# Block 0 normalised on VectorE, modulation rows behind the projections, loads on two queues, and other moves ahead of the first attention step

### What does this kernel compute?

```python
mod = (silu(c) @ wmod).reshape(2, 6, 1, 128)
sa, ca, ga, sb, cb, gb = ...
h = layernorm(x) * (1 + ca) + sa
# inside the attention part, on h:
y = conv3(h) @ w_pw.T ; h = h + y            # "pointwise" with its taps
q, k, v = split(h @ w_qkv.T)                 # 16 heads of 8
q_phi, k_phi = elu(rope(q)) + 1, elu(rope(k)) + 1
num = q_phi . cumsum(k_phi x v) ; den = q_phi . cumsum(k_phi)
attn = (num / (den + 1e-6)) @ w_o.T
...
x = x + ga * attention_part(h)
h = layernorm(x) * (1 + cb) + sb
x = x + gb * routed_experts(h)
```

### What does the change do?

VectorE normalises block 0 (`first_xhat`, from mean and reciprocal root) where ScalarE did; GpSimd leaves out block 0's shift. The full modulation rows (`modulation_rows`) move on TensorE behind the four projections and on ScalarE behind the first features. The loads are issued on the queues of SyncE and ScalarE, with a semaphore for each. ScalarE normalises block 1 behind the projections' evictions; its transposes move behind the prefix sums of tile 0, and its evictions ahead of the loop. VectorE's wide product of tile 0 (`attend_wide(0)`) moves ahead of the wait for the exponentials. In place of 7 constant products at the start there are 36, 7 and 8 on an operand set by VectorE (`sparks`), and 10 more `warm` products in step 0. The load of the Exp table moves to behind the first Silu.

```diff
@@ -137,6 +137,7 @@
         shift = [sb(f"shift{i}", [P, TILES]) for i in range(2)]
         mhalf = sb("mhalf", [P, BT])
         zero = wuh[:, 0:2, :].bitcast(F32).rearrange("p e f -> p (e f)")
+        spark = sb("spark", [P, 3 * P], BF16)
         scT = sb("scT", [P, 2])
         scb = sb("scb", [P, 2, P])
         modT = sb("modT", [P, 2, 2])
@@ -176,7 +177,10 @@
 
         L = lambda n: [sem(f"{n}_{i}") for i in range(NBLK)]
         x_in = L("x_in")
-        small_in, mod_in, proj_in, w2_in, wd_in = (sem(n) for n in ("small_in", "mod_in", "proj_in", "w2_in", "wd_in"))
+        small_in, const_in, mask_in, mod_in, mod_rest_in, point_in, proj_in, w2_in, wd_in = (
+            sem(n) for n in ("small_in", "const_in", "mask_in", "mod_in", "mod_rest_in", "point_in", "proj_in", "w2_in",
+                             "wd_in"))
+        spark_ready, first_rstd = sem("spark_ready"), sem("first_rstd")
         wst_in = [sem(f"wst_in_{i}") for i in range(3)]
         w_high, w_split = sem("w_high"), sem("w_split")
         zero_ready, zeroed = sem("zero_ready"), sem("zeroed")
@@ -309,12 +313,10 @@
             xv = x.rearrange("b (t p) d -> p (b t) d", p=P)
             ov = out.rearrange("b (t p) d -> p (b t) d", p=P)
             sp.dma_start(tiles(x_sb, 0), tiles(xv, 0)).then_inc(x_in[0], 16)
-            sp.dma_start(s_sb[:], small).then_inc(small_in, 16)
-            sp.dma_start(c_sb[:], const).then_inc(small_in, 16)
-            sp.dma_start(cm_sb[:], cmask).then_inc(small_in, 16)
-            sp.dma_start(wmod_sb[:], wmod).then_inc(mod_in, 16)
+            sp.dma_start(c_sb[:], const).then_inc(const_in, 16)
+            sp.dma_start(proj_sb[:, P:6 * P], proj[:, P:6 * P]).then_inc(proj_in, 16)
             sp.dma_start(tiles(x_sb, 1), tiles(xv, 1)).then_inc(x_in[1], 16)
-            sp.dma_start(proj_sb[:], proj).then_inc(proj_in, 16)
+            sp.dma_start(wmod_sb[:, 2 * D:MOD * D], wmod[:, 2 * D:MOD * D]).then_inc(mod_rest_in, 16)
             sp.dma_start(wst[:], w1).then_inc(wst_in[0], 16)
             for b in range(2, NBLK):
                 sp.dma_start(tiles(x_sb, b), tiles(xv, b)).then_inc(x_in[b], 16)
@@ -430,7 +432,9 @@
                     for t in range(t0 + j0, t0 + min(n, j1)):
                         scatter(k, t, firsts_in if k == 0 else seconds_in[q])
 
-            inv_std(0, 0)
+            pool.wait_ge(var_ready[0], 1)
+            pool.wait_ge(pool_step, step(g.tensor_scalar(tiles(ve[0], 0), tiles(mv[0], 0)[:, :, 1], LN_EPS, None, ALU.add)))
+            g.tensor_tensor(tiles(rstd[0], 0), tiles(ve[0], 0), mhalf[:], ALU.pow).then_inc(first_rstd, 1)
             inv_std(0, 1)
             for s in range(STEPS):
                 b, f = divmod(s, BT)
@@ -477,11 +481,16 @@
         def _(act):
             a_ = nc.scalar
 
-            act.wait_ge(small_in, 48)
+            a_.dma_start(s_sb[:], small).then_inc(small_in, 16)
+            a_.dma_start(proj_sb[:, 0:P], proj[:, 0:P]).then_inc(point_in, 16)
+            a_.dma_start(wmod_sb[:, 0:2 * D], wmod[:, 0:2 * D]).then_inc(mod_in, 16)
+            a_.dma_start(cm_sb[:], cmask).then_inc(mask_in, 16)
+            act.wait_ge(small_in, 16)
             a_.activation(scT[:], s_sb[:, S_C:S_C + 2], ACT.Silu).then_inc(sc_ready, 1)
+            a_.preload_act_table(ACT.Exp)
 
             def normalise(i, blk, src, dst, done):
-                act.wait_ge(rstd_ready[i], blk + 1)
+                act.wait_ge(rstd_ready[i], blk + i)
                 for j in range(BT):
                     t = BT * blk + j
                     last = a_.activation(dst[:, j, :], src[:, t, :], ACT.Identity, bias=shift[i][:, t:t + 1],
@@ -505,8 +514,7 @@
                 a_.activation(up_weights(k)[0][:, k % E1, :], wst[:, k % E1, :], ACT.Copy).then_inc(w_high, 1)
 
             def xhat(blk):
-                if blk >= 1:
-                    act.wait_ge(hT_ps, blk)
+                act.wait_ge(hT_ps, blk)
                 normalise(0, blk, x_sb, xh, xh_ready)
 
             def xhat2(blk):
@@ -630,12 +638,8 @@
                 act.wait_ge(route_shift, q + 1)
                 a_.activation(group(h3r, q)[:, :, D + 2], gt_[:, 0:n], ACT.Tanh, scale=0.5).then_inc(route_exp, 1)
 
-            xhat(0)
             hT_evac(0)
-            xhat(1)
-            a_.preload_act_table(ACT.Exp)
             x1_evac(0)
-            modulation_rows()
             qkv_evac(0)
             qkv_evac(1)
             act.wait_ge(rot0_ready, 1)
@@ -643,9 +647,13 @@
             a_.activation(qk[:, 0], phi[:, 0, 0], ACT.Relu).then_inc(exp0_ready, 1)
             qkv_evac(2)
             qkv_evac(3)
+            xhat(1)
             act.wait_ge(rot_ready, 1)
             a_.activation(rot_b[:, 1:], phi[:, 0, 1:], ACT.Exp)
             a_.activation(qk[:, 1:], phi[:, 0, 1:], ACT.Relu).then_inc(exp_ready, 1)
+            hT_evac(1)
+            qT_evac(0)
+            modulation_rows()
             for s in range(STEPS):
                 b, f = divmod(s, BT)
                 e = s - LAG
@@ -664,10 +672,11 @@
                         attT_evac(s - 1)
 
                 if f == 0:
-                    if live(b + 1):
+                    if b >= 1 and live(b + 1):
                         hT_evac(b + 1)
                     silus(0)
-                    query(s)
+                    if b >= 1:
+                        query(s)
                     if live(b - 2):
                         gwT_evac(b - 2)
                     attended(s)
@@ -751,6 +760,7 @@
             def after(k=None):
                 dve.wait_ge(dve_step, n[0] if k is None else k)
 
+            v.memset(spark[:], 1.0).then_inc(spark_ready, 1)
             v.memset(hT[:, :, 0:2], 0.0).then_inc(pads_ready, 1)
 
             statistics = []
@@ -766,10 +776,20 @@
                     last = v.bn_aggr(tiles(mv[i], blk)[:, j, :], st[:, j, :])
                 last.then_inc(var_ready[i], 1)
 
-            def modulation():
+            def first_xhat():
+
+                dve.wait_ge(first_rstd, 1)
+                for j in range(BT):
+                    last = v.tensor_scalar(xh[:, j, :], x_sb[:, j, :], mv[0][:, j, 0:1], rstd[0][:, j:j + 1],
+                                           ALU.subtract, ALU.mult)
+                last.then_inc(xh_ready, 1)
+
+            def modulation_inputs():
                 dve.wait_ge(sc_ready, 1)
                 v.tensor_copy(scb[:], scT[:, :, None].broadcast_to([P, 2, P])).then_inc(scb_ready, 1)
                 v.tensor_scalar(hbg[:], s_sb[:, S_BG:S_BG + 1], 0.5, None, ALU.mult)
+
+            def modulation():
                 dve.wait_ge(mod_ps, 1)
                 v.tensor_copy(modT[:, 0, :], ps[:, B_D, 0:2])
                 v.tensor_scalar(modT[:, 1, :], ps[:, B_D, 2:4], 1.0, None, ALU.add).then_inc(mod_ready, 1)
@@ -799,7 +819,9 @@
 
             def tap_weights():
 
-                dve.wait_ge(proj_in, 16)
+                dve.wait_ge(small_in, 16)
+                dve.wait_ge(const_in, 16)
+                dve.wait_ge(point_in, 16)
                 for k in range(2):
                     v.tensor_scalar(taps[:, k, :], proj_sb[:, 0:P], s_sb[:, S_DW + k:S_DW + k + 1], None, ALU.mult)
                 v.scalar_tensor_tensor(taps[:, 2, :], proj_sb[:, 0:P], s_sb[:, S_DW + 2:S_DW + 3], ident,
@@ -853,6 +875,7 @@
                 step(rotated(0, 1, BT))
                 after()
                 v.tensor_tensor(phi[:, 0, 1:], phi[:, 0, 1:], rot_b[:, 1:], ALU.add).then_inc(rot_ready, 1)
+                attend_wide(0)
                 dve.wait_ge(exp_ready, 1)
                 v.scalar_tensor_tensor(phi[:, 0, 1:], rot_b[:, 1:], 1.0, qk[:, 1:], ALU.min, ALU.add) \
                     .then_inc(phi_ready, 1)
@@ -880,16 +903,20 @@
                 o_ = kv[:, t % 2, :].rearrange("p (m h d) -> p m h d", m=DH, h=HEADS)
                 v.tensor_tensor(o_, k_, v_, ALU.mult).then_inc(kv_ready, 1)
 
-            def attend(t):
-
-                j, first, lastt = t % BT, t % TPB == 0, t % TPB == TPB - 1
-                q_ = phi[:, t // BT % 2, j, 0:D]
+            def attend_wide(t):
+
+                q_ = phi[:, t // BT % 2, t % BT, 0:D]
                 dve.wait_ge(cum_ps, t + 1)
                 if t >= 1:
                     dve.wait_ge(att_ready, t)
                 v.tensor_tensor(qp[:, 0:DH * D].rearrange("p (m c) -> p m c", m=DH),
                                 ps[:, B_KV:B_KV + 2, :].rearrange("p b (m c) -> p (b m) c", m=4),
                                 q_[:, None, :].broadcast_to([P, DH, D]), ALU.mult).then_inc(cum_read, 1)
+
+            def attend_rest(t):
+
+                j, first, lastt = t % BT, t % TPB == 0, t % TPB == TPB - 1
+                q_ = phi[:, t // BT % 2, j, 0:D]
                 dve.wait_ge(tail_ps, t + 1)
                 a = step(v.tensor_tensor(qp[:, DH * D:CH], ps[:, B_M, 0:D], q_, ALU.mult))
                 if not lastt:
@@ -1127,9 +1154,10 @@
                 dve.wait_ge(back_i_ready, e + 1)
 
             ln1(0)
-            dve.wait_ge(small_in, 48)
```

(31 more changed lines are left out.)

### What did one profiled run look like?

One profiled execution on the slowest core, in us unless ns is written; L12 is line 12 of the kernel. 1 busy time (PEld: TensorE's weight loads), 2 busy tenths in 40 slices (PEclk: granted clock), 3 DMA queues, 4 the chain that ended last, 5 costly groups with the idle time before them and its releaser, 6 DMA issues.

```text
span 344.3 us, 5173 instructions
## 1 busy us (share of the span) xinstructions
PE 284.6 (83%) x1738; PEld 223.5 (65%) x1738; DVE 220.7 (64%) x708; ACT 146.8 (43%) x281; POOL 125.2 (36%) x147
## 2 busy tenths in 40 slices
PE   1888778879599899989899889999828799999900
PEld 1454444456567688658678679889826598999900
DVE  2269999994658886599856474454882636455305
ACT  3543362447825347342644463746000455433200
POOL 4102391192200203411102156245768425555730
PEclk9999999998899999999999999999956899999985
DMA  7996003000120000000000001001011312311138
GB/s 233 406 382 249 3 1 122 2 0 0 26 99 0 0 2 1 3 1 0 2 2 0 1 18 47 2 17 50 31 41 55 107 59 69 98 43 40 53 128 269
DMA packets 11913, 22.88 MB, mean 66 GB/s; under 512 B 1904, under 2 KB 6128, under 8 KB 11248
## 3 DMA queue, kind: packets, MB, share of 16 engines
q1 hardware_dynamic: 9264, 17.26, 14.5%
q0 software_dynamic: 2048, 4.25, 3.7%
q10 hardware_dynamic: 576, 1.05, 0.8%
HBM read 13.02 MB, written 9.54 MB: 66 GB/s over the span
## 4 chain that ended last, share of the span: by engine, by line
PE 50%; DVE 18%; ACT 8%; issue 8%; POOL 7%; DMA 5%; SPq 1%; POOLq 0%; ACTq 0%; DVEq 0%
PE ps L1274 47%; POOL line L420 3%; DVE qp L890 2%; DVE nd L902 2%; DMA wide<-chosen 2%; DMA proj_sb<-in_proj 2%; POOL rstd L389 2%; ACT xm L487 1%; DVE kv L881 1%; DVE phi L863 1%; ACT hid L618 1%; DVE st L763 1%; POOL phi L417 1%; PE ps L1597 1%; DMA phi<-line 1%
## 5 line engine op out<-in xcount | busy, mean ns | idle before, releaser
L1274 PE MATMUL ps<-w_sb,hid 128*128 128x128 f32 x448 | 53.5, 278 | 0.6 <-DVE acc L981 0.6
L1274 PEld LDWEIGHTS ps<-w_sb,hid 128*128 128x128 f32 x448 | 52.4, 194 | 1.7 <-DVE acc L981 0.8
L618 ACT ACTIVATE hid<-ps,s_sb 128x512 f32<-128x512 f32 x56 | 37.5, 685 | 21.1 <-PE ps L1274 20.5
L1274 PE MATMUL ps<-h2h,w1h 128*128 128x512 f32 x80 | 36.2, 452 | 4.6 <-ACT hid L618 4.3
L420 POOL DMA_INDIRECT line<-h3r,dest_i x32 | 31.4, 982 | 15.9 <-issue 8.5
L1274 PE MATMUL ps<-kv,c_sb 128*128 128x512 f32 x64 | 32.1, 626 | 2.2 <-DVE qp L890 2.1
L1274 PE MATMUL ps<-h2h,w1l 128*128 128x512 f32 x80 | 32.0, 400 | 0.0
L1274 PE MATMUL ps<-h2l,w1h 128*128 128x512 f32 x80 | 31.8, 398 | 0.0
L1274 PEld LDWEIGHTS ps<-wd_sb,hid 128*128 128x128 f32 x256 | 29.7, 192 | 0.9 <-ACT hid L293 0.2
L1274 PE MATMUL ps<-wd_sb,hid 128*128 128x128 f32 x256 | 30.0, 275 | 0.0
L890 DVE TENSOR_TENSOR qp<-ps,phi 128x1024 f32<-128x1024 f32 x16 | 19.5, 1218 | 16.3 <-PE ps L1274 16.3
(11 more groups left out here) (213 smaller groups left out, 565.0 us busy)
## 6 DMA issues: line engine op xcount, KB each, us to landing
line<-wuh SPq DMA_DIRECT2D x8, 262.0 KB, 13.5
phi<-line SPq DMA_DIRECT2D x8, 262.0 KB, 2.7
wd_sb<-in_w_down SPq DMA_DIRECT2D x1, 2048.0 KB, 12.3
chosen<-wuh SPq DMA_DIRECT2D x4, 512.0 KB, 11.9
wst<-in_w_up SPq DMA_DIRECT2D x2, 1024.0 KB, 5.1
x_sb<-in_x SPq DMA_DIRECT2D x4, 256.0 KB, 6.2
wst<-in_w SPq DMA_DIRECT2D x1, 1024.0 KB, 7.3
w_sb<-in_w SPq DMA_DIRECT2D x1, 1024.0 KB, 10.0
```

The costliest lines, as they stand in the source:

```text
L618: a_.activation(hidden(e, u % FC), ps[:, B_UP[u % 2], :], ACT.Silu, bias=s_sb[:, c:c + 1]).then_inc(hid_ready, 1)
L1274: return m.matmul(o, l, r, start=start, stop=stop)
```

### How fast was the old version?

| what | value |
|---|---|
| median of 3 runs | 344.59 us (343.26 to 349.27) |
| profiled execution: its own time, its span | 346.08 us, 344.3 us |
| PE busy, share of span | 284.6 us, 83% |
| DVE / ACT / POOL busy | 220.7 / 146.8 / 125.2 us |
| mean granted TensorE clock | 0.948 of full speed |
| chain that ended last, by engine | PE 50%, DVE 18%, ACT 8%, issue 8%, POOL 7%, DMA 5% |

### What did the forecast say?

Until about 33 us a chain of small tasks waiting on other engines bounds the kernel; from 60 us TensorE is nearly always busy. Gains of 3.7 and 0.2 us gave 344.6 - 3.9 = 340.7 us, between 336.5 and 343.5.

### Faster or slower?

Change in run time: -1.4%.

The changed kernel takes 340.27 us (median of 12; 339.19 to 343.02) beside 345.37 us for the kernel before in the same comparison: a ratio of 0.9861, 95% interval 0.9833 to 0.9888, or 4.8 us less by the ratio, faster but within 2%. A second comparison of the unchanged pair gave 341.4 beside 345.24 us, 0.9882 (0.9850 to 0.9914), or 4.1 us. The forecast was 340.7 us.

A forecast was written before the change was run, and what follows sets the result against it.

The forecast's parts named there:

- the gain lies in an earlier prologue and shifts everything behind it: Whole kernel: a prologue ending earlier moves all unchanged later stages, from 344.6 to 340.7 us; faster by under 2% given 0.81.
- the sum of 3.9 us: Up to block 0's features: 3.7 us from an earlier projections start plus 0.2 us at ScalarE's first eviction.
- the stretch behind them, counted at nothing: From block 0's features to tile 1's wide product (27.22 to 33.17 us before): length kept, no gain counted.
- block 0's projections start 3.7 us earlier, near 12.9 us: Prologue on TensorE: projections start near 12.9 instead of 16.66 us, the convolution starting near 9.6 instead of 12.60.
- VectorE's faster normalisation: Block 0's start: four VectorE operations under 1.0 us, rows ready near 7.5 instead of 8.73 us, transposes and eviction ending near 9.6.
- where ScalarE loaded a table (0.6 was forecast): Between block 0's convolution and projections: of TensorE's 1.31 us wait for ScalarE, about 0.6 us of table load goes.
- The further 0.2 us that were counted for ScalarE's first eviction of the projections: Block 0's projections: 0.2 us gained because ScalarE no longer copies modulation rows ahead of the first eviction.
- the modulation rows hold up the convolution: TensorE's prologue: the rows, 2.69 us ahead of the convolution, no longer stand there, so it starts near 9.6 us.
- its case for a slower end: Early products' pattern leaves the clock low through some 23 us of dense TensorE work, costing 11 us: about 352 us; slower 0.03.
- the end of the 36: TensorE's start: 36 constant products from about 0.9 us end between 5.6 and 9.4, likely near 7.5 us.
- the wide product moved ahead gives nothing: Behind block 0's features: 1.2 us leaves VectorE's path, counted at nothing because TensorE's transpose, block 1's convolution and prefix sums decide.
- the clock behind the prologue would not decide: Dense TensorE work: clock expected to stay high as before and later stages to shift unchanged; a slower kernel given 0.03.

### Why was the prediction right in its time, and where its steps were wrong?

The main cause: a chain of waits from the first load to tile 1's attention sets when everything behind it runs, and the change shortens it by 3.9 us in the first pair of traces: 2.5 us up to block 0's features, 1.1 us by VectorE's wide product of tile 0, moved into a wait, and 0.2 us by a small VectorE product that no longer meets GpSimd's work. From about 40 to 72 us of the span every stage of the changed kernel is 3.88 us earlier than before. The later stages pass that on roughly (in a second pair of traces 4.66 us at 72 us of the span and 3.4 at its end), and by the ratios the kernel takes 4.8 us less in one comparison (340.27 beside 345.37 us, interval 3.9 to 5.8), 4.1 in another.

**That the gain lies in an earlier prologue and shifts everything behind it: right.** 340.7 us was forecast and 340.27 measured; the forecast gain was 3.9 us from 344.6, the measured one 4.8 from 345.37. But the sum of 3.9 us was put together wrongly. All of it was expected by block 0's features, where 2.5 us came, and the stretch behind them, counted at nothing, gave 1.4. That the two errors cancel is luck.

**That block 0's projections start 3.7 us earlier, near 12.9 us: wrong in size.** They start at 14.18 instead of 16.66 us, 2.5 us earlier. The step that failed took VectorE's faster normalisation for what brings the transposes forward, and put their end with the eviction at 9.6 us; it came at 10.38. The normalised rows are there at 7.89 us (7.5 was forecast; the four operations took 1.11 us, estimated at under 1.0), but the transposes use the same accumulator bank as the modulation product and follow it, and that product began only at 7.92 us, where it had begun at 6.93 in the kernel before. In the first trace it waited for its weights. Their 128 KB, issued third on ScalarE's queue at 1.76 us, landed only at 7.87, while other loads on SyncE's queue were under way; before, all 384 KB of these weights had come within 4.1 us of their issue. The page DMA: Bandwidth & Descriptors of the Trainium skill, section Issuing engines are not separate DMA queues, says that loads issued from several engines interleave on the same DMA engines, so that a second queue saves only issue time. The trace agrees: this small load took 6.11 us from issue to landing. But the weights were not alone. In the execution with the wide product put back they landed near 6.7 us, and the 36 constant products still kept TensorE until 8.01, so that the transposes began at 8.93 us as in the first trace: weights that land earlier would not have been enough. With ScalarE normalising again in the changed kernel the transposes start 0.3 us later and the time (340.20 us) is no higher.

The 2.5 us are made up as follows, by the two timelines: transposes 0.29 us earlier and 0.43 shorter (0.63 for 1.06 us), 1.36 less between the eviction and the convolution, where the modulation rows stood, and 0.46 less between convolution and projections, where ScalarE loaded a table (0.6 was forecast); the convolution itself took 0.07 more. The further 0.2 us that were counted for ScalarE's first eviction of the projections did not come: from the projections' start to the features' end it is 10.56 us before and 10.54 after.

**That the modulation rows hold up the convolution: right, and dependent on the constant products.** Put back ahead of it, they delay the projections by 1.3 us, counted from the landing of the weights. But the rows had also kept TensorE busy ahead of the convolution. Without the 51 constant products at the start the convolution takes 4.83 instead of 2.81 us and the projections start at 17.07 us, 0.4 later than before the change, and the median rises to 342.87 us. The products, which nobody reads, keep the gain of the moves from being lost to the clock. In its sum the forecast used them only for when TensorE is free (that their pattern could lower the clock was its case for a slower end), and put the end of the 36 between 5.6 and 9.4 us; they ended at 7.22 in the first trace and near 8.0 in three others.

**That the wide product moved ahead gives nothing: wrong.** It was argued that TensorE's convolution and prefix sums decide from the features to tile 1's wide product. VectorE had no idle time there: outer product, wide product, the reduction and another outer product fill the stretch from 27.25 to 33.17 us, and the prefix sums were ready at 31.89 us. Moved into the wait for the exponentials, the 1.2 us product shortens this path by 1.13 us. With it put back, tile 1's wide product comes at 30.66 instead of 29.53 us and the kernel takes 342.89 us.

**That the clock behind the prologue would not decide: right, but it blurs the comparison.** The first two traces differ by 6.0 us, of which 1.7 come from tile 6's prefix sums (3.46 us at the lower clock before, 1.94 after). In another execution of the kernel before they took 1.94 us, and its span was 1.4 us shorter. With the modulation rows put ahead in the changed kernel they took 3.64 us, starting at 73.33 us, while three other variants, which reached them at 72.66, 73.75 and 75.29, kept the clock. So the low stretch comes and goes between executions of one kernel, and the 1.7 us can't be put down to the change. The changed kernel itself kept the clock there in both of its traces; whether it loses it as often as the kernel before is not shown. TensorE: Matmul & The Clock Gate of the Trainium skill, section What's actually happening, says that the activity window behind the clock is "free-running — it doesn't reset when your kernel starts"; the differing executions agree. How much of the 0.2 to 0.9 us between the chain's 3.9 and the 4.1 to 4.8 of the ratios is more than chance stays open. So does what the loads on two queues, the moves of block 1's work and the ten further products ahead of block 1's convolution each give, as no run took one of them away alone, and what the early constant products would give in the kernel before.

### What carries over to other kernels?

In a chain of small tasks ask at each join which input comes last: an operation sped up ahead of a join gains nothing beyond the next latest input, here a load of 128 KB in one execution and the constant products in another. To tell which engine bounds a stretch, look for the one without idle time between its ends, and move work of that engine into a wait that it has elsewhere. When work is moved off TensorE's path, see what it did for the clock, and compare several executions before giving a difference in clock to the change.

### What was not expected of the hardware?

- A small VectorE product of two operands in on-chip memory (`att`) took 0.39 or 0.40 us by itself and 0.86 or 0.87 us where GpSimd's split of weights (1.27 us from 36.14 us in the kernel before) ran when it started. In a second execution of that kernel, where the split began after it, it took 0.40. The changed kernel had 0.40, and 0.86 with the wide product put back. SBUF — State Buffer of the Trainium skill, section SBUF: two separate sides, says that a VectorE operation with two such inputs and a GpSimd operation that reads the same memory exclude each other on a shared port; these four cases agree.
- The row of the granted clock shows 1.00 from the first microsecond and falls below only where the level later changes, though in the kernel before seven constant products took 1.65 us at 7.77 us and eight took 1.04 us at 20.84. In the kernel without early constant products it shows 1.00 throughout a convolution whose equal products took from 1.19 down to 0.59 us. So for the start the length of equal products tells the clock, not that row.
